# Moving the last scaling of the dense rows from VectorE to ScalarE in a four-layer graph kernel

## The chip, the cores and the metric

The kernel runs on one core of one Trainium2 chip. The metric is the device time of one execution in microseconds (us), from the program's start to its end on the chip; several executions are made and their median is taken. The core has five engines with their own instruction streams that meet only at semaphores: TensorE (PE in the profile, its weight loads PEld), VectorE (DVE), ScalarE (ACT), GpSimd (POOL) and SyncE (SP, which here only starts transfers). An engine works through its stream strictly in order; a wait holds everything behind it.

## What is computed

100,000 nodes have 48 features each, and 25,000 edges join them. Four graph layers run one after the other, each followed by adding its input and a layer norm over the 48 features:

```python
x = _layernorm(x + _L0_gnn_ref(x, edge_index, edge_weight))          # 10 propagation steps
x = _layernorm(x + _L1_gnn_ref(x, src, dst, edge_weight, W, bias))   # agg @ W + bias
x = _layernorm(x + _L2_gnn_ref(x, edge_index, W, b))                 # relu(agg @ W.T + b)
x = _layernorm(x + _L3_gnn_ref(x, ...))                              # gated messages, inner layer norm
```

Each layer sums messages of a node's edges. A node that starts no edge gets an empty sum, so its row goes through a fixed sequence: scale, add a constant row, norm, four times. The kernel calls these the dense rows: all 100,352 padded rows are computed as if they had no edge, written to `out`, and the rows of nodes with edges are scattered over them at the end.

## The kernel before

**Stages.** First the edges are sorted and ranked (to about 1,160 us in the trace), then seven bodies of the kind `FIRST` prepare the edge rows (to about 1,455 us). Then comes the stage that matters here: nine passes s = 0 to 8 over the edges that have to be propagated (kind `STEP` for s below 8, `LAST` for s = 8), and after each pass, and once ahead of the first, one side body (kind `SIDE1` for the first five, `SIDE3` for the last five). In this run a pass has two bodies, j = 0 and j = 1. After about 2,685 us three more layers over the edges follow; they touch no dense rows.

**Dense pairs.** The dense rows are cut into 28 pairs of units; a pair is 2 x 14 rows of 48 features on each of the 128 partitions, 128 x 1344 numbers of f32. Each of the 28 bodies of the middle stage carries one pair with it: pair 0 goes with the first side body, and then three with each pass: q = 3s+1 (j = 0), 3s+2 (j = 1) and 3s+3 (the side body). Pair and body are independent in their data; they share the engines, in an order that is written out by hand in each engine's stream.

**The stream of VectorE for one pair** is `dve_pair` (from L1832): messages of the body, the pair's first product (L1854, into `ut`), small 128x28 steps that find four nested norms, `finish` of the body's first chunk, the last centring of the rows (L1892), `carry`, `spread`, `finish_norm` of chunk 0; then the pair's last variance (L1899, L1900), a wait for ScalarE's square root, the reciprocal (L1902) and the scaling `udone = ut * reciprocal` (L1904), 1344 columns in one product; then `finish` and `finish_norm` of chunk 1. `finish` ends, except for `STEP`, in a sum (L1560) and a centring (L1561) of 672 columns.

**The stream of ScalarE** is `act_pair` (from L1204): copies of positions (`cont_s`, L1153) and of the 1792 columns `same_s` (L1167) that TensorE's products L2157 read; `pair_square` (L1210), loads of the next pair, square roots (L1214), `chunk_end` of chunk 0, the last root, a wait for `s_uo` and the transfer of `udone` to `out` (L1236, 672 KB), then `chunk_end` of chunk 1, which is empty for `STEP` and otherwise a square (L1121) and a root (L1126) per norm: one norm for `LAST`, two for `SIDE1` and `SIDE3`.

**Semaphores.** `s_uo` counts finished `udone` pairs; VectorE also waits for it ahead of the next pair's L1854, which overwrites `ut`. `s_uow` counts landed output transfers; it guards `udone`. `s_uvar` tells ScalarE that a variance is there, `ROOTS` = 5 times per pair. TensorE's `dense_dots` (L2110) and the tail products (L2147) stand ahead of its L2157 in the next body.

Of the kernel before, what the change touches and what calls it, by code (L numbers as in the profile page):

```python
# [19 lines left out]
CH = 14  # L20
CHUNKS = TILES // CH
# [20 lines left out]
UNITS = DROWS // CH  # L42

CHUNK_COUNTS = [22, 4, 10, 12, 12, 22, 17, 23]
UNIT_COUNTS = [6, 19]

ALU = mybir.AluOpType
ACT = mybir.ActivationFunctionType
# [69 lines left out]
def build(nc, node_table, x_dense, x_turned, edge_table, index_cols, src_cols, edge_rows, cf_in, ch_in, w1, b1, w2t, b2,  # L118
          g1t, gb1, g2t, gb2, embt, adaptt, gamma, beta, out):
    with ExitStack() as ctx:  # L120
# [3 lines left out]
        def sem(name):  # L124
            return ctx.enter_context(nc.semaphore(name))
# [57 lines left out]
        def arena16(at, n):  # L183
# [31 lines left out]
        us = early[:, at_c + 2 * P:at_c + 2 * P + 8 * 2 * CH].rearrange("p (k v t) -> p k v t", k=8, v=2)  # L215
# [56 lines left out]
        ux, ut, usq, udone = (unit[:, 2 * k * CH * F:2 * (k + 1) * CH * F].rearrange("p (v t c) -> p v t c", v=2, c=F)  # L272
                              for k in range(4))
# [12 lines left out]
        def bank(b, n=512, parts=P, at=0):  # L286
            return ps[0:parts, b * 512 + at:b * 512 + at + n]
# [32 lines left out]
        s_ucen, s_usq, s_uvar, s_usd = sem("s_ucen"), sem("s_usq"), sem("s_uvar"), sem("s_usd")  # L320
        s_cnt, s_rt = sem("s_cnt"), sem("s_rt")
        s_ux, s_uo, s_uow = sem("s_ux"), sem("s_uo"), sem("s_uow")
# [19 lines left out]
        EDGE_LN, ROOTS = 3, 5  # L342
# [6 lines left out]
        UOW_EDGES = CHUNKS * EDGE_LN * 16  # L349
# [22 lines left out]
        def step_kind(s):  # L372

            return LAST if s == STEPS else STEP
# [64 lines left out]
        def counted_units(j):  # L439

            return j * UNIT_COUNTS[0]

        def counted_pairs(q):

            e, d = UNIT_COUNTS
            return q * d + CHUNKS * e
# [66 lines left out]
        def cen_of_pair(q, k):  # L513

            return q * 2 + (CHUNKS * EDGE_LN + k)

        def root_of_pair(q, k):

            return q * ROOTS + (CHUNKS * EDGE_LN + k)

        def ln_of_chunk(kind, s, nb, j, u, l=0):

            return counted("norm", kind, s, nb, j) + (u * (PER_BODY["norm"][kind] // 2) + l)
# [476 lines left out]
        def _(act):  # L1000
# [142 lines left out]
            def load_pair(q):  # L1143
                act.dma_start(ux.rearrange("p v t c -> p (v t c)"),
                              x_dense[:, q * (2 * CH * F):(q + 1) * (2 * CH * F)]).then_inc(s_ux, 16)
                act.dma_start(xt[0:2 * F, :], x_turned[:, q * (CH * P):(q + 1) * (CH * P)]).then_inc(s_ux, 16)

            def positions(kind, s, j, b, u, first=False):

                if not first:  # L1150
                    act.wait_ge(s_agg[u], counted("body", kind, s, nb, j))
                    settled(act)
                nc.scalar.copy(cont_s[:, u, :], cont_m[:, bass.ds(b * (2 * P) + u * P, P)]).then_inc(s_conts[u], 1)  # L1153

            def sums(kind, s, j, b, u, first=False):

                m = counted("body", kind, s, nb, j)
                if not (first and u == 0):
                    act.wait_ge(s_agg[1 - u], m + u)
                settled(act)  # L1160
                if kind in THROUGH:
                    act.wait_ge(s_half, counted("half", kind, s, nb, j) + (u + 1))
                    nc.scalar.copy(aggt[:, 0:GC], ps[0:F, 0:GC]).then_inc(s_halfc, 1)
                    act.wait_ge(s_tail[u], m + 1)
                    nc.scalar.copy(aggt[:, GC:2 * GC], ps[0:F, 0:GC]).then_inc(s_aggt[u], 1)
                else:
                    nc.scalar.copy(same_s[:], same[:, bass.ds(b * (2 * CH * P) + u * CH * P, CH * P)]).then_inc(s_aggt[u], 1)  # L1167
# [36 lines left out]
            def act_pair(q, around):  # L1204

                kind, s, j, b = around

                def pair_square(l):
                    act.wait_ge(s_ucen, cen_of_pair(q, l) + 1)
                    nc.scalar.activation(usq, ut, ACT.Square).then_inc(s_usq, 1)  # L1210

                def pair_root(k, dst, src, eps):
                    act.wait_ge(s_uvar, root_of_pair(q, k) + 1)
                    nc.scalar.activation(dst, src, ACT.Sqrt, bias=eps, scale=1.0 / F).then_inc(s_usd, 1)  # L1214

                positions(kind, s, j, b, 0)
                positions(kind, s, j, b, 1)
                if kind not in THROUGH:
                    sums(kind, s, j, b, 0)
                pair_square(0)  # L1220
                if q + 1 < UNITS // 2:
                    load_pair(q + 1)
                pair_root(0, coefs[:, :, :, 0], us[:, 0], eps_c[:, 2:3])
                if kind in THROUGH:
                    sums(kind, s, j, b, 0)
                pair_root(1, us[:, 4], us[:, 2], qc[:, 3:4])
                pair_root(2, us[:, 5], us[:, 3], qc[:, 4:5])
                pair_root(3, us[:, 6], us[:, 2], eps_c[:, 0:1])
                sums(kind, s, j, b, 1)
                act.wait_ge(s_rest, q * 2 + 1)  # L1230
                nc.scalar.copy(coef_t.rearrange("p v c -> p (v c)"), bank(3, 2 * P, CH * BASIS)).then_inc(s_ctc, 1)
                pair_square(1)
                chunk_end(kind, s, j, 0)
                pair_root(4, us[:, 4], us[:, 0], 0.0)
                act.wait_ge(s_uo, q + (CHUNKS + 1))
                act.dma_start(out_dense[:, q * (2 * CH * F):(q + 1) * (2 * CH * F)], udone.rearrange("p v t c -> p (v t c)")).then_inc(s_uow, 16)  # L1236
                chunk_end(kind, s, j, 1)
# [6 lines left out]
            for s in range(STEPS + 1):  # L1244
                q, kind, t = s * PAIRS + 1, step_kind(s), s + 1
# [9 lines left out]
        def _(dve):  # L1255
            own, own_c, own_u = Chain(dve, s_own_v), Chain(dve, s_own_c), Chain(dve, s_own_u)
            v = nc.vector
# [511 lines left out]
            def edge_layer(j, l, first=False):  # L1769
# [7 lines left out]
                if l == EDGE_LN - 1:  # L1777
                    ins.then_inc(s_uo, 1)
                    assert own_u.k == UNIT_COUNTS[0], f"UNIT_COUNTS 0 counts {own_u.k}"
                else:  # L1780
# [51 lines left out]
            def dve_pair(q, around):  # L1832
# [7 lines left out]
                def rooted(k):  # L1840
                    dve.wait_ge(s_usd, root_of_pair(q, k) + 1)

                def flat(x):
                    return x.rearrange("p v t c -> p (v t) c")

                def per_node(x):
                    return x.rearrange("p v t -> p (v t)").unsqueeze(2).broadcast_to([P, 2 * CH, F])
# [51 lines left out]
                own_u.link(v.tensor_reduce(us[:, 0], usq, AX_X, ALU.add))  # L1899
                v.tensor_tensor(us[:, 0], us[:, 0], us[:, 7], ALU.add).then_inc(s_uvar, 1)  # L1900
                rooted(4)
                own_u.link(v.reciprocal(us[:, 1], us[:, 4]))  # L1902
                dve.wait_ge(s_uow, q * 16 + UOW_EDGES)
                v.tensor_tensor(flat(udone), flat(ut), per_node(us[:, 1]), ALU.mult).then_inc(s_uo, 1)  # L1904
                assert own_u.k == UNIT_COUNTS[1], f"UNIT_COUNTS 1 counts {own_u.k}"
                part(finish, 1)
                part(finish_norm, 1)
# [11 lines left out]
            for s in range(STEPS + 1):  # L1919
                q, kind, t = s * PAIRS + 1, step_kind(s), s + 1  # L1920
# [347 lines left out]
```

## Time and profile before

| | |
|---|---|
| median of 3 executions | 3178.01 us (3176.16 to 3178.84) |
| profiled execution, whole | 3173.9 us |
| its span, first to last instruction | 3172.3 us |
| TensorE busy | 2184.9 us, 69% |
| VectorE busy | 1979.7 us, 62% |
| GpSimd busy | 1748.0 us, 55% |
| ScalarE busy | 819.1 us, 26% |
| middle stage, 1460 to 2680 us: TensorE, VectorE, ScalarE busy | 958.8, 807.6, 276.9 us of 1220 |

Busy time is the sum of an engine's instructions. The chain of work is followed back from the last instruction, at each step to what released it; only what lies on it sets the end. In a timeline row, brackets give the engine's idle time ahead of the instruction and what ended it. PEclk is the granted TensorE clock in tenths of full speed, slice by slice.

### The profile page before, as it was taken

How to read it: one execution, taken by the hardware profiler on the slowest of the kernel's cores; microseconds unless marked ns; L12 is line 12 of the kernel's file. 1: busy time of each engine (PE TensorE's matmuls, PEld its weight loads, DVE VectorE, ACT ScalarE, POOL GpSimd, SP SyncE). 2: the span in 40 equal slices, each digit the busy share in tenths (PEclk: the TensorE clock that was granted, in tenths of full speed). 3: DMA queues.
4: the chain of work that ended last, by engine and by line, in shares of the span. 5: the costliest groups of instructions: out<-in, count | busy, mean ns of one | idle time of the engine just before them, and what ended most of it. 6: DMA issues, size and time to landing. Idle time of an engine off the chain costs nothing.

```text
span 3172.3 us, 46451 instructions
## 1 busy us (share of the span) xinstructions
PE 2184.9 (69%) x14158; PEld 1750.0 (55%) x14158; DVE 1979.7 (62%) x4318; ACT 819.1 (26%) x1652; POOL 1748.0 (55%) x1744
## 2 busy tenths in 40 slices
PE   7999578785798844556878778788697784534211
PEld 6777345553577744444667667666576564423211
DVE  7887788885355577775665665666767676222213
ACT  7777222321111122221222222222222121101000
POOL 7776167666767760004373563643735526677774
PEclk9999788887899955555555555555555555555555
DMA  2343244433633245444443434334444333322100
GB/s 64 68 100 89 68 109 106 109 103 88 185 74 83 61 106 146 113 149 126 143 127 115 142 104 148 114 109 137 117 131 124 96 99 81 97 59 61 23 25 9
DMA packets 261374, 318.16 MB, mean 100 GB/s; under 512 B 153330, under 2 KB 192612, under 8 KB 261094
## 3 DMA queue, kind: packets, MB, share of 16 engines
q1 hardware_dynamic: 164502, 187.62, 20.4%
q0 software_dynamic: 52416, 51.15, 8.4%
q10 hardware_dynamic: 44304, 77.63, 7.9%
q8 instruction: 63, 1.03, 0.1%
q14 instruction: 89, 0.73, 0.1%
HBM read 193.88 MB, written 126.49 MB: 101 GB/s over the span
## 4 chain that ended last, share of the span: by engine, by line
PE 45%; DVE 26%; issue 10%; POOL 8%; ACT 6%; DMA 3%; DVEq 1%; SPq 1%; POOLq 0%; ACTq 0%
PE ps L2157 9%; PE ps L1943 5%; PE ps L2170 4%; PE ps L2124 4%; POOL out L758 4%; PE ps L1952 3%; DVE same L1418 3%; PE ps L1959 3%; PE ps L2110 2%; PE ps L2145 2%; POOL mid L754 2%; DVE same L1295 2%; POOL shared L754 2%; DVE lns L1566 2%; PE ps L2049 2%
## 5 line engine op out<-in xcount | busy, mean ns | idle before, releaser
L754 POOL DMA_INDIRECT shared<-d_table,pidx x280 | 305.4, 1091 | 745.4 <-issue 460.4
L2157 PE MATMUL ps<-shared,same_s 128*128 128x48 f32 (+1 forms) x1792 | 408.7, 414 | 139.2 <-ACT same_s L1167 139.2
L2157 PEld LDWEIGHTS ps<-shared,same_s 128*128 128x128 f32 x1792 | 395.9, 331 | 159.9 <-issue 152.3
L754 POOL DMA_INDIRECT shared<-in_node_table,idx x392 | 411.3, 1049 | 132.0 <-issue 119.9
L754 POOL DMA_INDIRECT mid<-d_table,pidx x280 | 330.8, 1181 | 85.3 <-issue 85.3
L2147 PE MATMUL ps<-same,shared 128*48 (+3 forms) x1792 | 156.1, 220 | 310.7 <-DVE shared L1613 310.7
L2147 PEld LDWEIGHTS ps<-same,shared 128*48 128x48 f32 (+1 forms) x1792 | 150.8, 196 | 349.9 <-issue 349.6
L1952 PE MATMUL ps<-same 128*128 128x512 f16 (+1 forms) x1176 | 286.5, 409 | 75.4 <-DVE same L1408 44.6
L1943 PE MATMUL ps<-same 128*128 128x128 f16 x4116 | 247.2, 221 | 15.9 <-issue 8.7
L1943 PEld LDWEIGHTS ps<-same 128*128 128x128 f16 x4116 | 237.0, 99 | 31.0 <-issue 27.2
L758 POOL DMA_INDIRECT d_sorted<-shared,idx x196 | 216.5, 1105 | 66.0 <-issue 51.5
L1952 PEld LDWEIGHTS ps<-same 128*128 128x128 f16 x1176 | 126.6, 111 | 220.0 <-issue 121.5
L1295 DVE TENSOR_SCALAR same<-xt,early 128x896 f16<-128x896 f16 x588 | 223.0, 450 | 15.4 <-PE ps L1943 15.4
L2170 PE MATMUL ps<-cm,cont_s 14*128 14x336 f32 (+1 forms) x328 | 215.4, 808 | 0.0
L2145 PE MATMUL ps<-same,shared 128*48 128x128 f32 (+1 forms) x504 | 106.2, 396 | 141.8 <-DVE shared L1613 112.9
L2110 PEld LDWEIGHTS ps<-dots_r,xt 96*128 96x128 f32 x784 | 169.3, 331 | 49.1 <-issue 49.1
L1012 ACT ACTIVATE same<-xt,early 128x128 f16<-128x128 f16 x588 | 180.5, 388 | 33.0 <-PE ps L2007 25.1
L2110 PE MATMUL ps<-dots_r,xt 96*128 96x8 f32 x784 | 171.9, 362 | 23.2 <-DMA xt<-in_x_turned 23.0
L1121 ACT ACTIVATE late<-late 128x672 f32<-128x672 f32 x74 | 56.2, 760 | 508.0 <-DVE late L1561 486.3
L2145 PEld LDWEIGHTS ps<-same,shared 128*48 128x48 f32 x504 | 88.8, 186 | 165.5 <-issue 161.5
L1210 ACT ACTIVATE late<-late 128x1344 f32<-128x1344 f32 x56 | 74.1, 1323 | 303.7 <-DVE late L1892 175.0
L1301 DVE TENSOR_SCALAR same<-same,cf 128x896 f16<-128x896 f16 x392 | 148.2, 449 | 6.3 <-DMA same<-d_hilo 6.3
(306 smaller groups left out, 3980.7 us busy)
## 6 DMA issues: line engine op xcount, KB each, us to landing
same<-d_hilo SPq DMA_DIRECT2D x112, 224.0 KB, 3.5
d_table<-late SPq DMA_DIRECT2D x60, 343.0 KB, 2.3
late<-in_x_dense ACTq DMA_DIRECT2D x28, 672.0 KB, 4.7
xt<-in_x_turned ACTq DMA_DIRECT2D x28, 672.0 KB, 7.1
out<-late ACTq DMA_DIRECT2D x28, 672.0 KB, 3.6
shared<-d_y SPq DMA_DIRECT2D x46, 336.0 KB, 3.3
d_z<-late SPq DMA_DIRECT2D x46, 336.0 KB, 3.2
d_pref<-late SPq DMA_DIRECT2D x42, 343.0 KB, 2.8
```

The source lines that it names most:

```text
L754: pool.indirect_dma_start(dst, None, table, bass.IndirectOffsetOnAxis(ap=index, axis=0), bounds_check=rows - 1, oob_is_err=False).then_inc ...
L758: pool.indirect_dma_start(table, bass.IndirectOffsetOnAxis(ap=index, axis=0), src, None, bounds_check=rows - 1, oob_is_err=False).then_inc ...
L1012: ins = nc.scalar.activation(far16[h][:, k * P:(k + 1) * P], iota, ACT.Abs, bias=lo_n[:, at])
L1295: ins = v.tensor_scalar(ohh[h][:, k * BINS:(k + 1) * BINS], iota, hi_c[:, bass.ds(first_tile + k, 1)], None, ALU.is_equal)
L1301: ins = v.tensor_scalar(oht[h][:, b * GC:(b + 1) * GC], hi_b[h], cf[:, K_PART + b:K_PART + b + 1], None, ALU.is_equal)
L1943: ins = mm(ps[:, b * P:(b + 1) * P], ohh[h][:, k * BINS + b * P:k * BINS + (b + 1) * P], ohl[h][:, k * P:(k + 1) * P], start=False, stop=( ...
L1952: ins = mm(ps[:, (2 + 2 * h) * 512 + at:(2 + 2 * h) * 512 + at + w], tab[:, b * P:(b + 1) * P], oht[h][:, b * GC + at:b * GC + at + w], st ...
L2110: ins = mm(bank(2, 2 * DOTS, P, k * 2 * DOTS), xt[0:2 * F, k * P:(k + 1) * P], dots_r[:], start=True, stop=True)
L2145: ins = mm(ps[0:width, (k % GR) * P:(k % GR + 1) * P], msg, same[:, bass.ds(at, P)], start=True, stop=True)
L2147: ins = mm(bank(0, 1, width, u * CH + k), msg, same[:, bass.ds(at + (P - 1), 1)], start=True, stop=True)
L2157: mm(dst, same_s[:, k * P:(k + 1) * P], msg_f[:, u, k * width:(k + 1) * width], start=(k % GR == 0), stop=False)
L2170: ins = mm(bank(4 + 2 * u + half, GR * width), cont_s[:, u, :], cm[:, u, half * GR * width:(half + 1) * GR * width], start=False, stop=True)
```

## The change

VectorE no longer multiplies. It computes the reciprocal and signals it with a further count of `s_uvar` (six per pair instead of five, hence `var_of_pair`). ScalarE waits for it, waits for `s_uow`, and then runs 28 activations per pair, one for each 48 columns of `ut`: a copy with the node's reciprocal, a 128x1 column of `us`, as scale. The last of them counts `s_uo`, for which the output transfer (and VectorE's next pair) wait as before. The 28 stand behind `chunk_end` of chunk 0 and ahead of the transfer and `chunk_end` of chunk 1.

```diff
-UNIT_COUNTS = [6, 19]
+UNIT_COUNTS = [6, 18]

+        def var_of_pair(q, k):
+
+            return q * (ROOTS + 1) + (CHUNKS * EDGE_LN + k)

                 def pair_root(k, dst, src, eps):
-                    act.wait_ge(s_uvar, root_of_pair(q, k) + 1)
+                    act.wait_ge(s_uvar, var_of_pair(q, k) + 1)

                 chunk_end(kind, s, j, 0)
                 pair_root(4, us[:, 4], us[:, 0], 0.0)
+                act.wait_ge(s_uvar, var_of_pair(q, ROOTS) + 1)
+                act.wait_ge(s_uow, q * 16 + UOW_EDGES)
+                for w in range(2):
+                    for k in range(CH):
+                        ins = nc.scalar.activation(udone[:, w, k, :], ut[:, w, k, :], ACT.Copy, scale=us[:, 1, w, k:k + 1])
+                ins.then_inc(s_uo, 1)
                 act.wait_ge(s_uo, q + (CHUNKS + 1))
                 act.dma_start(out_dense[...], udone.rearrange("p v t c -> p (v t c)")).then_inc(s_uow, 16)
                 chunk_end(kind, s, j, 1)

                 rooted(4)
-                own_u.link(v.reciprocal(us[:, 1], us[:, 4]))
-                dve.wait_ge(s_uow, q * 16 + UOW_EDGES)
-                v.tensor_tensor(flat(udone), flat(ut), per_node(us[:, 1]), ALU.mult).then_inc(s_uo, 1)
+                v.reciprocal(us[:, 1], us[:, 4]).then_inc(s_uvar, 1)
```

## Rows read from the trace of the kernel before

**Rows 1.** The page: span, busy time, TensorE's clock by slice, the chain's shares.

```profile
span 3172.3 us, 46451 instructions
...
PE 2184.9 (69%) x14158; PEld 1750.0 (55%) x14158; DVE 1979.7 (62%) x4318; ACT 819.1 (26%) x1652; POOL 1748.0 (55%) x1744
...
PEclk9999788887899955555555555555555555555555
...
PE 45%; DVE 26%; issue 10%; POOL 8%; ACT 6%; DMA 3%; DVEq 1%; SPq 1%; POOLq 0%; ACTq 0%
```

**Rows 2.** Chain of work, side body after s = 3: start us, us, what.

```profile
2010.05 0.34 DVE early L1902
...
2014.77 0.87 DVE late L1561
...
2015.66 0.77 ACT late L1121
...
2023.15 0.86 DVE shared L1613
```

**Rows 3.** VectorE by form: line, operation, tiles, shapes, count | busy, mean ns.

```profile
L1904 DVE TENSOR_TENSOR late<-late,early 128x1344 f32<-128x1344 f32 x28 | 43.6, 1557 | 1.0
```

**Rows 4.** ScalarE's groups by form, same columns.

```profile
L1210 ACT ACTIVATE late<-late 128x1344 f32<-128x1344 f32 x56 | 74.1, 1323 | 303.7 <-DVE late L1892 175.0 <-DVE late L1854 128.7
L1043 ACT ACTIVATE same<-same,flag 128x128 f16<-128x128 f16 x196 | 60.3, 389 | 3.1
...
L1121 ACT ACTIVATE late<-late 128x672 f32<-128x672 f32 x74 | 56.2, 760 | 508.0 <-DVE late L1561 486.3 <-DVE late L1732 21.6
```

**Rows 5.** Timeline of ScalarE: start us, us, instruction; seven 128-column copies with scale.

```profile
121.34 2.15 ACT L1043 ACTIVATE same<-same,flag 128x128 f16<-128x128 f16 x7
123.41 2.14 ACT L1012 ACTIVATE same<-xt,early 128x128 f16<-128x128 f16 x7
```

**Rows 6.** Timeline of ScalarE where the pass s = 3 begins.

```profile
1895.52 0.48 ACT L1153 COPY cont_s<-cont_m 14x128 f32 x2
1895.90 1.68 ACT L1167 COPY same_s<-same 128x1792 f32 x1
```

**Rows 7.** Timeline of ScalarE, s = 3, j = 0 into j = 1.

```profile
1926.60 0.35 ACTq L1236 DMA_DIRECT2D out<-late  x1
1927.08 0.30 ACT L1153 COPY cont_s<-cont_m 14x128 f32 x1 [2.47 <-DVE late L1904]
...
1928.01 1.69 ACT L1167 COPY same_s<-same 128x1792 f32 x1
1935.23 1.32 ACT L1210 ACTIVATE late<-late 128x1344 f32<-128x1344 f32 x1 [5.54 <-DVE late L1854]
```

**Rows 8.** Timeline of VectorE, the same stretch.

```profile
1924.65 0.33 DVE L1902 RECIPROCAL early<-early 128x28 f32<-128x28 f32 x1 [0.29 <-ACT early L1214]
...
1927.66 0.86 DVE L1701 TENSOR_TENSOR late<-ps,coef 128x672 f32<-128x672 f32 x1 [1.09 <-PE ps L2170]
...
1933.64 1.55 DVE L1854 TENSOR_TENSOR late<-late,ps 128x1344 f32<-128x1344 f32 x1 [3.46 <-issue]
```

**Rows 9.** Timeline of TensorE, the same stretch.

```profile
1935.81 3.23 PE L2157 MATMUL ps<-shared,same_s 128*128 128x48 f32 x14
```

**Rows 10.** Timeline of VectorE, the `SIDE3` body after s = 5, then `LAST`.

```profile
2265.92 0.33 DVE L1902 RECIPROCAL early<-early 128x28 f32<-128x28 f32 x1 [0.29 <-ACT early L1214]
...
2572.64 0.33 DVE L1902 RECIPROCAL early<-early 128x28 f32<-128x28 f32 x1 [0.29 <-ACT early L1214]
```

**Rows 11.** Timeline of ScalarE, the same two bodies.

```profile
2271.31 0.76 ACT L1121 ACTIVATE late<-late 128x672 f32<-128x672 f32 x1 [5.42 <-DVE late L1561]
...
2578.04 0.76 ACT L1121 ACTIVATE late<-late 128x672 f32<-128x672 f32 x1 [5.43 <-DVE late L1561]
```

**Rows 12.** Chain of work, s = 5, into its side body.

```profile
2221.66 3.28 DMA d_z<-late
...
2225.47 3.41 DMA late<-d_gate
```

## The prediction, made before the changed kernel was run

> **What bounds the kernel now.** I read the page first [rows 1]: no engine is full. TensorE is busy for 69% of the span, VectorE for 62%, ScalarE for 26%, so the lightly loaded engine is given work. Shares don't decide here, since the chain of work alternates: TensorE holds 45% of it, VectorE 26%, ScalarE 6%. ScalarE's 6% are short hand-overs between two VectorE steps or between VectorE and TensorE, so the question is what stands behind the new work in ScalarE's stream at each of the 28 pairs. The pairs run in the middle stage, from about 1460 to 2685 us, where TensorE's granted clock is 0.5 of full in nearly every slice.
>
> Second, the chain at a side body's end [rows 2]. It runs through VectorE alone, with ScalarE as its servant: reciprocal L1902, the rows' scaling L1904, `finish` of chunk 1 with its centring L1561, at once ScalarE's square L1121, and so on until VectorE's message L1613 of the next pass, for which TensorE sits idle. A `LAST` body ends in the same way.
>
> Third, the same moment in a `STEP` body [rows 7 to 9]. There `chunk_end` is empty. VectorE waits after L1904 for TensorE, 1.09 us [rows 8], and the chain stays on TensorE, from L2170 of this body through L2110 and L2147 to L2157 of the next.
>
> So the 28 pairs are of two kinds. 16 go with `STEP` bodies (8 passes, j = 0 and 1). 12 have a `chunk_end` of chunk 1 behind them: 5 `SIDE1`, 5 `SIDE3`, 2 `LAST`.
>
> **Removed.** 28 products of 1557 ns, 43.6 us of VectorE [rows 3], with the self-wait between L1902 and L1904. In the 16 `STEP` pairs this is worth nothing: VectorE already waits 1.09 us for TensorE behind it [rows 8], and only waits longer. In the 12 others `finish` can start up to 1.56 us earlier. Whether that reaches the end depends on ScalarE.
>
> **Added on ScalarE.** Per pair 28 copies of 128x48 with a pointer as scale. The nearest row is the same operation with the same kind of scale at 128 columns in f16, L1043, 389 ns [rows 4]. Back to back, seven of them start at 121.34 and the next instruction at 123.41 [rows 5]: 2.07 / 7 = 0.296 us from start to start, so neighbours overlap by 0.093 us. A column costs (1323 - 760) / 672 = 0.84 ns in f32 (L1210 against L1121 [rows 4]). Eighty columns less make 0.067 us less: 0.322 us for one, 0.229 us from start to start. The 28 take 27 x 0.229 + 0.322 = 6.50 us. In all that is 182 us on ScalarE for 43.6 us off VectorE.
>
> The bounds of the spacing. Above: 0.296 us, if shortening an instruction doesn't shorten the spacing; the 28 then take 27 x 0.296 + 0.32 = 8.3 us. Below: 0.19 us, which is what two position copies without a pointer take, (1895.90 - 1895.52) / 2 [rows 6]; then 27 x 0.19 + 0.29 = 5.4 us. I take 0.229, because it comes from the same operation with the same operands and the columns' price is measured; the copies below lack the pointer.
>
> The Trainium skill, page "ScalarE: Activation LUTs", section "Rules for kernel authors", says to put a plain multiplication on VectorE and not on ScalarE. It speaks against this change. The rows agree in that the work grows fourfold, 1.56 us against 6.50; but the rule says nothing of whether the growth is paid. By the whole of it on the path, 28 x (6.50 - 1.56), the sum would be +138 us; the rows below say it isn't.
>
> **The `STEP` pairs: hidden.** Take pass 3, j = 0. L1902 ends at 1924.98 [rows 8]. The copies run from 1925.0 to 1931.5. The output transfer, issued at 1926.60 before, goes out at 1931.52. From that issue to the start of `same_s` there were 1.41 us, with both position copies between (1926.60 to 1928.01 [rows 7]); so `same_s` starts at 1932.93 at the latest and ends at 1934.62. TensorE's L2157 reads it at 1935.81 [rows 9]: 1.2 us to spare. VectorE's next L1854, which now waits for `s_uo` from ScalarE, runs at 1933.64 [rows 8], 2.1 us after the copies. ScalarE's next own work, L1210 at 1935.23 [rows 7], finds it free by 0.6 us. The cover is TensorE's L2110 and L2147. Cost 0. If the copies took 8.3 us, L1210 would be 1.2 us late and `same_s` 0.6 us late, so up to 1.2 x 16 = 19 us more. Where j = 1 is followed by a side body, ScalarE's stream is the same or lighter ahead of L1210.
>
> **The 12 others: paid.** Behind the wait for the reciprocal stand, in this order, the 28 copies, the transfer, and L1121, for which VectorE waits (L1566). Before, from the end of L1902 to the start of L1121:
> - `SIDE1`: 2010.39 to 2015.66, 5.27 us [rows 2]
> - `SIDE3`: 2266.25 to 2271.31, 5.06 us [rows 10, 11]
> - `LAST`: 2572.97 to 2578.04, 5.07 us [rows 10, 11]
>
> After: 0.02 us to see the semaphore (L1561 ends at 2015.64, L1121 starts at 2015.66 [rows 2]), 6.50 of copies, 0.02 for the wait on their own end, 0.48 from the transfer's issue to the next instruction (1926.60 to 1927.08 [rows 7]): 7.02 us. VectorE's part is by then ready, 1.5 us earlier than before, and waits. L1121 is late by 1.75 us in `SIDE1`, 1.96 in `SIDE3` and 1.95 in `LAST`. What is late next is everything behind, since the chain runs on through L1566 to L1613 and TensorE.
>
> Sum: 5 x 1.75 + 5 x 1.96 + 2 x 1.95 = 22.5 us. Each microsecond in the length of the 28 copies is worth 12 us. Bounds: with 5.4 us, 22.5 - 12 x 1.1 = +9; with 8.3 us, 22.5 + 12 x 1.8 = +44, with the 19 of the `STEP` pairs +63. The profiled execution took 3173.9 us whole, so 3196.4 after; the median of the runs is 4.1 us above that execution, and 3178.0 + 22.5 = **3200.5 us**.
>
> **Other terms, costed at nothing.** The output transfer leaves 4.9 us later. It is issued ahead of the next pair's first step (L1854, 1933.64 [rows 8]), and the next copies, which wait for `s_uow`, come only at that pair's end. After pass 4 and later its new place falls on two transfers of the chain, the 3.28 us write of `d_z` and the 3.41 us read of `d_gate` [rows 12], 5 times. If the 672 KB held each up by half, it would be 3.3 us each time, 17 in all.
>
> **The rivals.**
> 1. The copies space out as the 128-column ones do, 0.296 us: +44 to +63, 3222 to 3241. For it: no row has pointer-scaled copies of 48 columns. Against: the columns' price holds from 672 to 1344 columns, and shorter instructions are closer together in rows 6. Chance 0.10.
> 2. The copies are nearly free for the path, and the shorter VectorE chain wins: faster than before. Place: the 12 ends. L1121 can start when both L1561 and the transfer's issue are through. It decides at a length of 5.06 - 0.52 = 4.5 us, a spacing of 0.156 us; from there down to 3.0 us the gain grows to 1.56 x 12 = 19 us, 3159. It needs less than the 0.19 of the pointer-free copies, for which no row speaks. Chance 0.02.
> 3. Between these: a spacing at or under 0.19, 3187 or less but still not faster: 0.05, of which 0.03 lie within the bound of no change.
> 4. The moved transfer collides with those of the chain: 3204 to 3217. Chance 0.06.
> 5. The clock: TensorE's longer idle at 12 places lets its clock rise or moves a stretch in which it is high. The page has it at 0.5 in almost the whole stage [rows 1], with idle ends at every side body already in it, so 2 us more there should change nothing. Chance 0.03, either way, some 10 us.
>
> My forecast, the copies at about 0.23 us and paid 12 times, has 0.74, with 3194 to 3207 as its own range.
>
> **How the numbers follow.** A difference of 0.2%, 6.4 us, is about what a measurement of this kernel can tell from none. Only a copy length under 5.0 us would bring the time under 3184.4. So faster 0.02, same 0.03, slower 0.95. The range reaches from just above the lower bound's 3187 to some way into rival 1 and over rival 4: 3189 to 3215.
>
> **What would show it.** Right: L1904 gone; a ScalarE group of 784 copies, near 0.32 us each; L1121 behind them in 12 bodies with ScalarE's own line or nothing as its releaser, and VectorE's L1566 waiting some 4 us there; L2157 of the next `STEP` body still right behind L2147; TensorE's idle before L2147 at a pass's start grown by about 1.8 us. Wrong: a group mean of 0.389; L1854 or L2157 waiting for ScalarE in `STEP` bodies; longer landings of `d_gate`.

## The result, and the profile after

The changed kernel took 3209.9 us in the median of four runs (3205.4 to 3210.3), beside 3178.4 us for the kernel before (four runs, 3176.2 to 3180.8). The ratio is 1.0096, with a 95% interval of 1.0078 to 1.0113: slower by 31.5 us. A second measurement, beside runs of its own of the kernel before, gave 3206.5 us (6 runs) against 3182.6 (17 runs), ratio 1.0068 [1.0052, 1.0084]: slower by 24 us. The forecast was 3200.5, that is +22.5 us, with 3189 to 3215 as its range. The profiled execution of the changed kernel took 3205.4 us, its span 3203.8.

The page of the changed kernel answers to [rows 1]: busy time of each engine, then the shares of the chain.

```profile
PE 2196.9 (69%) x14158; PEld 1759.0 (55%) x14158; DVE 1937.1 (60%) x4290; ACT 998.1 (31%) x2436; POOL 1725.0 (54%) x1744
...
PE 47%; DVE 26%; issue 9%; ACT 9%; POOL 5%; DMA 3%; DVEq 1%; SPq 1%; ACTq 0%; POOLq 0%
```

VectorE lost 42.6 us of work and ScalarE gained 179. Its share of the chain rose from 6% to 9%. ScalarE is busy for 31% of the span, and the kernel is slower all the same.

ScalarE's new group by form (count | busy us, mean ns | idle before), beside [rows 4]:

```profile
L1243 ACT ACTIVATE late<-late,early 128x48 f32<-128x48 f32 x784 | 179.7, 320 | 11.1 <-DVE early L1912 11.1
```

A copy of 48 columns takes 320 ns; 322 had been worked out. (The lines have shifted: L1243 is the copies, L1246 the output transfer, L1125 the square that was L1121, L1214 the one that was L1210, L1912 the reciprocal that was L1902; VectorE's lines are ten higher, TensorE's eight.)

The chain of work of the changed kernel in the side body after s = 3, the place of [rows 2]: start us, us, what.

```profile
2025.08 0.34 DVE early L1912
2025.42 0.02 issue
2025.44 6.42 ACT late L1243 x28
2031.87 0.02 issue
2031.89 0.35 ACTq L1246
2032.24 0.05 issue
2032.29 0.77 ACT late L1125
2033.06 0.02 issue
2033.08 0.86 DVE lns L1576
```

This is the change's price in nine lines. The chain used to go from the reciprocal through six VectorE instructions (the scaling and `finish`) to the square. Now it goes through the 28 copies, then through the issue of the transfer, and only then reaches the square. From the reciprocal's end to the square's start it takes 2032.29 - 2025.41 = 6.88 us, where it took 5.27. VectorE meanwhile does its part of `finish` and stops. Two of its timeline rows there (start us, us, instruction, [idle before it <- what ended that]):

```profile
2028.29 0.86 DVE L1571 SCALAR_TENSOR_TENSOR late<-lns,late 128x672 f32<-128x672 f32 x1
2033.08 0.85 DVE L1576 TENSOR_REDUCE lns<-late 128x14 f32<-128x672 f32 x1 [3.93 <-ACT late L1125]
```

The centring L1571 now starts 3.21 us after the reciprocal and not 4.72, so the 1.5 us are saved. They are then waited away: 3.93 us for the square, where the same wait was 0.83 us in the kernel before:

```profile
2016.46 0.85 DVE L1566 TENSOR_REDUCE lns<-late 128x14 f32<-128x672 f32 x1 [0.83 <-ACT late L1121]
```

### The profile page after: what moved, and what is told of

Same layout as the page of the kernel before. It is cut to its first block, busy times and chain, and to the rows that moved or that the text cites. A ratio compares the mean times of both kernels' runs of the same rounds, so it can differ in the third digit from the quotient of the medians.

```text
span 3203.8 us, 47207 instructions
## 1 busy us (share of the span) xinstructions
PE 2196.9 (69%) x14158; PEld 1759.0 (55%) x14158; DVE 1937.1 (60%) x4290; ACT 998.1 (31%) x2436; POOL 1725.0 (54%) x1744
## 4 chain that ended last, share of the span: by engine, by line
PE 47%; DVE 26%; issue 9%; ACT 9%; POOL 5%; DMA 3%; DVEq 1%; SPq 1%; ACTq 0%; POOLq 0%
PE ps L2165 9%; PE ps L1951 5%; PE ps L2178 4%; PE ps L2132 4%; PE ps L1960 3%; DVE same L1428 3%; PE ps L2153 3%; PE ps L1967 3%; POOL out L762 2%; PE ps L2118 2%; PE ps L2163 2%; ACT late L1243 2%; DVE lns L1576 2%; DVE same L1305 2%; PE ps L2057 2%
## 5 line engine op out<-in xcount | busy, mean ns | idle before, releaser
L2155 PE MATMUL ps<-same,shared 128*48 (+3 forms) x1792 | 156.1, 220 | 326.4 <-DVE shared L1623 326.4
L758 POOL DMA_INDIRECT mid<-d_table,pidx x280 | 309.6, 1106 | 85.4 <-issue 85.4
L2155 PEld LDWEIGHTS ps<-same,shared 128*48 128x48 f32 (+1 forms) x1792 | 150.8, 196 | 365.6 <-issue 365.3
L1951 PEld LDWEIGHTS ps<-same 128*128 128x128 f16 x4116 | 237.3, 99 | 31.2 <-issue 27.4
L1125 ACT ACTIVATE late<-late 128x672 f32<-128x672 f32 x74 | 56.2, 760 | 445.9 <-DVE late L1571 419.0
L1243 ACT ACTIVATE late<-late,early 128x48 f32<-128x48 f32 x784 | 179.7, 320 | 11.1 <-DVE early L1912 11.1
```

What stands on the lines that cost most here:

```text
L758: pool.indirect_dma_start(dst, None, table, bass.IndirectOffsetOnAxis(ap=index, axis=0), bounds_check=rows - 1, oob_is_err=False).then_inc ...
L1243: ins = nc.scalar.activation(udone[:, w, k, :], ut[:, w, k, :], ACT.Copy, scale=us[:, 1, w, k:k + 1])
L1951: ins = mm(ps[:, b * P:(b + 1) * P], ohh[h][:, k * BINS + b * P:k * BINS + (b + 1) * P], ohl[h][:, k * P:(k + 1) * P], start=False, stop=( ...
L2155: ins = mm(bank(0, 1, width, u * CH + k), msg, same[:, bass.ds(at + (P - 1), 1)], start=True, stop=True)
```

## The experiments

To find out where the time comes from, each kernel's 28 pairs are compared with those of before. I take the start of the last reciprocal of each pair, kernel minus before, and its growth from one pair to the next. A growth that follows a pair with a `chunk_end` is the price of that end. A growth between j = 0 and j = 1 is the price of a `STEP` pair. A growth into a side body belongs to that body. All columns refer to the profile of before that stands ahead of the prediction. The last side body, with the twelfth end, lies behind the last reciprocal, in the tail. In the sixth column two of the eight values are left out: in the kernels with copies in all 28 pairs the first and the seventh grew by 0.06 and 0.33 us, for which no cause was found, and the two of e8_38 are given below.

| kernel | after the 5 `SIDE1` ends | after the first 4 `SIDE3` ends | after the 2 `LAST` ends | j = 0 to 1, most of 8 | in the `SIDE1` bodies of s = 0 to 3 | in the next 4 side bodies, sum | start, tail |
|---|---|---|---|---|---|---|---|
| changed | 1.57 1.58 1.56 1.59 1.39 | 1.79 1.79 1.79 1.75 | 1.43 1.47 | 0.0 | 1.67 3.22 1.53 1.15 | 0.9 | 1.2, 3.8 |
| changed, second profile | 1.57 1.59 1.56 1.56 1.39 | 1.80 1.79 1.79 1.76 | 1.43 1.52 | 0.0 | 2.21 2.21 0.87 1.67 | 0.8 | 1.7, 1.1 |
| changed, third profile | 1.66 1.58 1.54 1.58 1.38 | 1.79 1.79 1.81 1.76 | 1.42 2.13 | 0.0 | -1.38 1.79 1.42 3.17 | 1.5 | 0.8, 1.9 |
| before, second profile | near 0 | near 0 | -0.02 -0.31 | 0.0 | 3.15 0.07 -0.12 0.24 | 1.1 | 1.9, 3.4 |
| before, third profile | near 0 | near 0 | -0.04 -0.24 | 0.0 | 3.14 0.00 -0.09 0.11 | 1.3 | 4.7, 6.2 |
| e1_step_only | -0.01 -0.01 -0.02 -0.02 -0.22 | 0.17 -0.02 -0.01 -0.05 | -0.39 -0.24 | 0.0 | 0.11 0.05 0.16 0.10 | 1.6 | 10.3, 3.3 |
| e2_ends_only | 1.59 1.58 1.57 1.59 1.38 | 1.81 1.82 1.81 1.77 | 1.44 1.83 | 0.0 | 1.95 1.82 1.62 1.68 | 1.0 | 9.5, 3.8 |
| e3_spread | -1.61 -1.53 -1.55 -1.54 -1.69 | -1.52 -1.49 -1.52 -1.58 | -1.24 -0.04 | 0.0 | 3.18 0.43 1.70 2.39 | 1.0 | 3.7, -0.5 |
| e4_wide | -1.02 -1.01 -1.04 -1.01 -1.21 | -0.80 -0.81 -0.81 -0.84 | -1.16 -0.20 | 0.0 | 1.24 1.25 1.24 0.13 | 4.8 | -0.4, 0.3 |
| e5_vector_delay | 1.50 1.48 1.78 1.44 1.25 | 1.45 1.45 1.44 1.40 | 1.09 1.56 | 0.0 | 3.16 0.99 1.68 2.20 | 0.8 | 2.0, 3.2 |
| e7_once_4 | 6.50 -0.02 0.31 -0.02 -0.21 | -0.02 -0.03 -0.02 -0.05 | -0.38 -0.28 | 0.0 | 1.44 3.14 2.92 0.06 | 0.7 | -4.8, 1.2 |
| e11_spread_again | -1.60 -1.54 -1.53 -1.54 -1.74 | -1.53 -1.53 -1.54 -1.57 | -1.24 -0.05 | 0.0 | 2.08 2.31 1.48 1.63 | 0.6 | 1.7, 6.0 |
| e8_38 | 3.42 3.42 3.40 3.43 3.22 | 3.64 3.64 3.64 3.60 | 3.27 3.28 | 0.15 | 3.19 3.12 2.91 3.16 | 3.8 | 2.4, 3.7 |

### The copies in the `STEP` pairs alone, and at the 12 ends alone

The pairs are split in two kernels. Only those in a list are scaled by ScalarE; the others keep VectorE's product, with its wait for the earlier transfer.

```diff
+COPIED = [q for q in range(28) if q not in (0, 3, 6, 9, 12, 15, 18, 21, 24, 25, 26, 27)]
...
+                if q in COPIED:
+                    act.wait_ge(s_uvar, var_of_pair(q, ROOTS) + 1)
+                    act.wait_ge(s_uow, q * 16 + UOW_EDGES)
+                    for w in range(2):
+                        for k in range(CH):
+                            ins = nc.scalar.activation(udone[:, w, k, :], ut[:, w, k, :], ACT.Copy, scale=us[:, 1, w, k:k + 1])
+                    ins.then_inc(s_uo, 1)
```

For the ends alone the list is turned round.

> The 16 pairs in STEP bodies are scaled by ScalarE as in the change, the 12 others by VectorE as before. Theory A (only the 12 pairs with a norm of chunk 1 behind the copies pay): no difference, ratio 0.999 to 1.001. Rival B (the copies cost by their number, through an instruction supply, a memory port or the later output transfer): 16/28 of 31 us, +18 us, ratio 1.006.

> The reverse: copies on ScalarE only in the 12 pairs of SIDE1, SIDE3 and LAST bodies. Theory A: the whole loss of the change, +31 us, ratio 1.010. Rival B: 12/28 of it, +13 us, ratio 1.004.

With the 16 `STEP` pairs alone: 3181.0 us (12 runs) against 3179.3 (25 runs of before), ratio 1.0007 [0.9995, 1.0019]. Its group of 448 copies is there, 102.7 us of new work on ScalarE for 24.9 us less on VectorE, and nothing comes of it. With the 12 ends alone: 3208.6 us (5 runs), ratio 1.0085 [1.0070, 1.0101], +29 us, as much as the whole change within the noise. Rival B's +18 us for the first and +13 us for the second lie outside their intervals. The split of the pairs into 16 hidden and 12 paid holds. The changed kernel shows why, in the pair of [rows 7 to 9]; first ScalarE, then TensorE:

```profile
1938.92 6.42 ACT L1243 ACTIVATE late<-late,early 128x48 f32<-128x48 f32 x28 [0.40 <-DVE early L1912]
1945.36 0.35 ACTq L1246 DMA_DIRECT2D out<-late  x1
...
1946.24 1.68 ACT L1171 COPY same_s<-same 128x1792 f32 x1
1949.13 1.32 ACT L1214 ACTIVATE late<-late 128x1344 f32<-128x1344 f32 x1 [1.22 <-DVE late L1864]
```

```profile
1947.38 2.40 PE L2155 MATMUL ps<-same,shared 128*48 x28
1949.71 3.22 PE L2165 MATMUL ps<-shared,same_s 128*128 128x48 f32 x14
```

`same_s` ends at 1947.92 and TensorE reads it at 1949.71, 1.8 us later, right behind its own L2155. ScalarE sits idle for another 1.22 us before L1214. Nobody waits for the copies.

### Copies of twice the width, and ten copies more

To price the length itself, one kernel scales the rows of two nodes at a time, 14 copies of 96 columns. Both take the first node's reciprocal deviation; every second node's own is left out.

```diff
-                    for k in range(CH):
-                        ins = nc.scalar.activation(udone[:, w, k, :], ut[:, w, k, :], ACT.Copy, scale=us[:, 1, w, k:k + 1])
+                    for k in range(0, CH, 2):
+                        ins = nc.scalar.activation(udone[:, w, k:k + 2, :], ut[:, w, k:k + 2, :], ACT.Copy, scale=us[:, 1, w, k:k + 1])
```

> 14 copies of 96 columns per pair instead of 28 of 48; two neighbouring nodes get the first one's scale, which leaves out every second node's own deviation. Length of the copies 14 x 0.269 + 0.09 = 3.9 us instead of 6.4. Theory A: the norm of chunk 1 starts at 3.9 + 0.5 us after the reciprocal, earlier than the 5.27 and 5.06 us of before: 5 x 0.9 + 7 x 0.7 = -9 us, ratio 0.997. If the loss of the change hung on something other than the length (the order in the stream, the semaphores, the transfer), it would stay above 1.005.

The other splits ten of the 28 copies of each pair into two of 24 columns, so that a pair has 38 copies.

```diff
-                        ins = nc.scalar.activation(udone[:, w, k, :], ut[:, w, k, :], ACT.Copy, scale=us[:, 1, w, k:k + 1])
+                        parts = 2 if w == 0 and k < 10 else 1
+                        for c in range(0, F, F // parts):
+                            ins = nc.scalar.activation(udone[:, w, k, c:c + F // parts], ut[:, w, k, c:c + F // parts], ACT.Copy,
+                                                       scale=us[:, 1, w, k:k + 1])
```

> The change with 10 of the 28 copies of a pair cut into two halves of 24 columns: 38 copies, same result. Length 6.42 + 20 x 0.209 - 10 x 0.229 = 8.3 us. The 12 ends are 1.9 us later again, +23 us beyond the change, so +50 to +54 against before. In STEP bodies from j = 0 into j = 1 the square of the next pair has 1.22 us of idle ahead of it and becomes 0.7 us late, but same_s only 0.1 us: up to 0.7 x 8 = +5 us if VectorE has no reserve behind it, about 0 if it has. Rival (the cover in STEP bodies is thinner than read): more than +60 us.

The first took 3176.6 us (12 runs) against 3179.3, ratio 0.9989 [0.9979, 0.9998], -3 us where -9 had been expected; the second 3236.5 us (6 runs) against 3182.6, ratio 1.0146 [1.0118, 1.0174], +54 us. Their timelines of ScalarE: two rows of the wide copies in the side body after s = 3, then three of the 38 copies in a `STEP` body.

```profile
2009.83 3.82 ACT L1243 ACTIVATE late<-late,early 128x96 f32<-128x96 f32 x14 [0.39 <-DVE early L1912]
2014.08 0.76 ACT L1125 ACTIVATE late<-late 128x672 f32<-128x672 f32 x1 [0.43 <-ACT late L1243]
```

```profile
1951.23 8.26 ACT L1245 ACTIVATE late<-late,early 128x24 f32<-128x24 f32 x38 [0.40 <-DVE early L1915]
...
1960.40 1.68 ACT L1171 COPY same_s<-same 128x1792 f32 x1
1961.99 1.32 ACT L1214 ACTIVATE late<-late 128x1344 f32<-128x1344 f32 x1
```

With lengths of 3.82, 6.42 and 8.26 us the price of an end after `SIDE1` is -1.0, +1.6 and +3.4 us: a microsecond of copies is a microsecond of path, 12 times. The length at which an end would cost nothing is 6.42 - 1.58 = 4.8 us after `SIDE1` and 6.42 - 1.79 = 4.6 us after `SIDE3`; for the latter the prediction had 4.5. With 38 copies the cover in the `STEP` pairs is used up. ScalarE has no idle time left between `same_s` and L1214. Six of the eight j = 0 pairs now cost about 0.15 us each, the other two 0.68 and 0.51. That is well under the 1.2 that the prediction had as its upper bound for copies of 8.3 us: `same_s` ends at 1962.08, and TensorE's group that reads it begins at 1962.23, 0.13 us behind the end of its own previous one.

In both kernels the later side bodies grew as well, by 4.8 and 3.8 us in sum. That growth is in two transfers of the chain, the write of `d_z` and the read of `d_gate` in the side bodies after s = 4 to 7. The output transfer of the pair j = 1 leaves ahead of them, at another time in each kernel:

| kernel | output transfer issued, us after the pair's last reciprocal | writes of `d_z`, four passes | reads of `d_gate` | sum |
|---|---|---|---|---|
| before | 1.95 | 3.48 3.28 3.09 3.10 | 3.55 3.41 3.45 3.25 | 26.6 |
| before, second profile | 1.95 | 3.40 3.34 3.44 3.36 | 3.49 3.49 3.63 3.75 | 27.9 |
| e4_wide | 4.22 | 4.57 3.74 3.77 4.28 | 3.64 3.44 3.35 4.63 | 31.4 |
| changed | 6.81 | 2.70 2.69 2.70 2.68 | 4.02 4.43 4.28 4.14 | 27.6 |
| e8_38 | 8.66 | 2.96 2.69 2.68 2.68 | 5.60 4.58 4.03 5.20 | 30.4 |

The two transfers after s = 7 in the chains of e4_wide and e8_38:

```profile
2478.38 4.28 DMA d_z<-late
...
2483.55 4.63 DMA late<-d_gate
```

```profile
2526.99 2.68 DMA d_z<-late
...
2530.57 5.20 DMA late<-d_gate
```

The write starts 5.25 us after the reciprocal. With 14 wide copies the output transfer lands at 7.3 to 8.2 us, while `d_z` is written; with 38 copies it lands only at 13.6 to 15.1 us and is under way while `d_gate` is read. So the time at which the output transfer leaves goes with which of the two is slow, and the two make up the whole growth, 31.4 - 26.6 and 30.4 - 26.6 us. (The third profile of before has 28.1 us, so some 1.5 us of a difference can be chance.) The splits say the same: with copies at the ends alone the transfer leaves at 1.95 us and the writes take 3.3 to 3.7 us; with copies in the `STEP` pairs alone it leaves as in the changed kernel and they take 2.7 to 2.8. This is part of why the wide copies gained less than the 9.9 us of their ends in the table; the `SIDE1` bodies took some of the rest.

### A delay of the same size with ScalarE left alone

Only the twelve ends get a delay, in the kernel before: VectorE does the product a second time, into a tile that nobody reads.

```diff
                 v.tensor_tensor(flat(udone), flat(ut), per_node(us[:, 1]), ALU.mult).then_inc(s_uo, 1)
+                if q in (0, 3, 6, 9, 12, 15, 18, 21, 24, 25, 26, 27):
+                    v.tensor_tensor(flat(usq), flat(ut), per_node(us[:, 1]), ALU.mult)
```

> The kernel before, with one more VectorE product of 1344 columns (1.56 us, its result unused) behind the last scaling in the 12 pairs of SIDE1, SIDE3 and LAST bodies. ScalarE's stream is untouched. Lateness alone, 12 x 1.56 = +19 us. Theory C (the rest of the change's loss is TensorE's fast stretches in the SIDE1 bodies falling elsewhere once a pass has another length, whatever made it so): in the profile each SIDE1 body of s = 0 to 3 is 1 to 3 us longer between the reciprocal of the pair before and its own, +24 us or so in all. Rival D (the rest comes from ScalarE's copies themselves): +19 us, and those bodies are as long as before within 0.2 us.

3203.1 us (6 runs) against 3182.6 (17 runs), ratio 1.0058 [1.0042, 1.0075], +20.5 us. The product costs 1.55 us, twelve of them 18.6. The table shows 1.44 to 1.50 us at most of the ends, and beside them a growth inside the `SIDE1` bodies like the changed kernel's, 8.0 us in this profile. So this growth needs neither ScalarE's work nor its queue nor the moved transfer. It came with this delay of VectorE as with the copies. The time alone does not decide between the two theories, since the interval, +13 to +24 us, holds both +19 and +24; the profile does, and it is one profile.

### What grows inside the `SIDE1` bodies

The growth is TensorE's. Its timeline in the side body after s = 3, in the kernel before:

```profile
1975.03 3.07 PE L2145 MATMUL ps<-same,shared 128*48 128x128 f32 x14 [2.73 <-ACT same_s L1163]
1979.28 1.73 PE L2155 MATMUL ps<-w_sb,same_s 48*128 48x48 f32 x14 [1.18 <-ACT same_s L1165]
1982.29 3.19 PE L2155 MATMUL ps<-w_sb,same_s 48*128 48x48 f32 x14 [1.10 <-DVE cm L1651]
```

And in the changed kernel:

```profile
1988.91 2.63 PE L2153 MATMUL ps<-same,shared 128*48 128x128 f32 x14 [2.73 <-ACT same_s L1167]
1992.77 3.19 PE L2163 MATMUL ps<-w_sb,same_s 48*128 48x48 f32 x14 [1.23 <-ACT same_s L1169]
1997.32 3.19 PE L2163 MATMUL ps<-w_sb,same_s 48*128 48x48 f32 x14 [1.10 <-DVE cm L1661]
```

The waits are alike, but the second group of 14 matmuls takes 3.19 us and not 1.73. The first took 0.44 us less than before. From start to start the steps are 3.86 and 4.55 us where they were 4.25 and 3.01, and -0.39 and +1.54 make the 1.15 us of this body in the table. Four stretches of the kernel before show the reason: us, then busy time of each engine, and behind them TensorE's granted clock.

```profile
1974.00:1978.00 4.00, 2.97 (x14) 2.68 (x14) 0.00 (x0) 0.88 (x2) 2.99 (x3) 0.52 0.98 273
1978.00:1982.00 4.00, 2.01 (x17) 1.74 (x16) 2.02 (x8) 1.22 (x2) 2.99 (x3) 0.91 0.15 19
1982.00:1986.00 4.00, 3.71 (x15) 3.55 (x16) 2.17 (x11) 0.64 (x2) 3.04 (x4) 0.50 0.12 16
1992.00:2000.00 8.00, 6.31 (x40) 4.81 (x40) 6.09 (x11) 1.77 (x4) 6.48 (x6) 1.00 0.11 15
```

The page's slices of 80 us read 5 all through this stage, but inside them there are short stretches at full clock (1.0, the level of 2.4 GHz) among the rest at half of it (0.5, 1.2 GHz). A group of 14 matmuls inside such a stretch takes 1.7 us instead of 3.2. Where it falls on a group that the chain waits for, it is worth 1.5 us. In the body after s = 1 of the changed kernel, which grew by 3.22 us, two groups take 3.19 us, L2163 as above and this later one; in the kernel before they took 1.73 and 1.70:

```profile
1747.32 3.19 PE L2153 MATMUL ps<-same,shared 128*48 128x128 f32 x14 [1.08 <-ACT same_s L1167]
```

With 38 copies both groups take 3.19 us in all four bodies, which is their growth of 2.9 to 3.2 us each.

One more profile of the kernel before shows that the kernel itself does not fix the place. There, in the side body after s = 0, a group ran at 3.19 us that had taken 1.73 in the first profile:

```profile
1602.36 3.19 PE L2155 MATMUL ps<-w_sb,same_s 48*128 48x48 f32 x14 [1.18 <-ACT same_s L1165]
```

To see whether one shift of the phase is enough, four linked products are added to the first pair of the kernel before, and nothing else.

```diff
+                for _ in range(4 if q == 0 else 0):
+                    own_u.link(v.tensor_tensor(flat(usq), flat(ut), per_node(us[:, 1]), ALU.mult))
```

> The kernel before, with four such VectorE products (4 x 1.59 = 6.3 us) once, in pair 0 only. If TensorE's fast stretches follow a grid in absolute time, a single shift moves them in all SIDE1 bodies of s = 0 to 3, which then differ by 1 to 3 us each. If they follow what the pass itself does, only the body of s = 0 may change and the time is +6.3 us.

3186.2 us (12 runs) against 3182.6, ratio 1.0012 [0.9999, 1.0025]. The delay of 6.50 us shows once, after the first pair. In this profile three of the four bodies grew too, by 1.44, 3.14 and 2.92 us, and the fourth did not. So the place of the stretches can be another after a single shift. Neither expectation came out whole: not all four bodies changed, and more than the first did. The runs do not show this growth as a habit either: +3.7 us, at most +8, where the delay is 6.5 us already.

Last, both kernels were profiled again, since a single profile can't tell a kernel's habit from an execution's chance.

> The changed kernel again beside these, as the scale for the others: +28 to +32 us, ratio 1.009 to 1.010.

> The kernel before, a second profile. Theory C (the SIDE1 bodies of s = 0 to 3 are 1 to 3 us longer in the change because a pass has another length): here they are as long as in the first profile of before, within 0.2 us, as in the run with ScalarE's copies in STEP bodies only. Theory E (their length varies from execution to execution with where TensorE's fast stretches fall, and the first profile of before caught the short form in all four): some of them are 1 to 3 us longer here, with the same instructions.

> The same once more, for a third profile of the kernel before. Theory C: all four within 0.2 us of the first. Theory E: lengths spread by 1 to 3 us, and the span follows them.

> The changed kernel, a third profile. The 12 ends cost what they did, 1.57 after SIDE1, 1.79 after SIDE3, 1.4 after LAST. Theory C: the SIDE1 bodies are 1.0 to 3.2 us longer than in before again. Theory E: they are spread like those of before, and need not be longer.

The three profiles of before sum to 0, 3.3 and 3.2 us in these four bodies, with the whole difference in the body after s = 0. The three of the changed kernel sum to 7.6, 7.0 and 5.0. (The runs of the changed kernel among these gave +24 us, not the +28 to +32 expected.) In the bodies after s = 1, 2 and 3, the kernels that keep the length of a pass (two more profiles of before, and the one with the `STEP` pairs alone) lie within 0.25 us of the first profile in 9 of 9; the three profiles of the changed kernel are 0.87 to 3.22 us longer in 9 of 9. So the body after s = 0 behaved as theory E says, and the other three as theory C says. The mean growth against before is 6.5 - 2.2 = 4.3 us. What sets the rhythm of the fast stretches stays open: a changed length of the pass goes with it, but so did the single shift in one profile, which grew two of these three bodies with the delay in the first pass alone.

### A version that is faster than both

The copies only hurt because they stand ahead of the squares. VectorE's chain leaves ScalarE idle between a square and its root, and between a root and the next square. One kernel puts shares of the copies there and issues the transfer behind the last copies.

```diff
+                shares = {STEP: (28,), SIDE1: (14, 3, 8, 3), SIDE3: (14, 3, 11, 0), LAST: (15, 3, 10)}[kind]
+                copies(shares[0])
+                for l in range(norms):
+                    n = ln_of_chunk(kind, s, nb, j, 1, l)
+                    square(n)
+                    copies(shares[2 * l + 1])
+                    root(n, 3 if kind == LAST else 0)
+                    if 2 * l + 2 < len(shares):
+                        copies(shares[2 * l + 2])
```

> All 28 pairs on ScalarE, but in the 12 the copies are cut into shares that fill ScalarE's waits: 14 (LAST 15) ahead of the square L1121, 3 between square and root, the rest behind the root, and the transfer goes out after the last root. Theory A: nothing is late any more and VectorE's shorter chain shows, about 1.5 us in each of 12 bodies: -18 us, 3160, ratio 0.994. Rival B (cost by number): as the change, +31 us or somewhat less. If the TensorE clock in the SIDE1 bodies falls otherwise than before, some 5 us either way on top.

> The kernel with the copies cut into shares, again, timed beside before: -11 to -18 us, ratio 0.994 to 0.997. In the profile each of the 12 ends is 1.2 to 1.6 us earlier, 0 in the one ahead of the last side body; SIDE1 bodies anywhere from 0 to +3 us.

3168.7 us (7 runs) against 3179.3, ratio 0.9964 [0.9951, 0.9976]; repeated, 3167.9 us (5 runs) against 3178.5 (9 runs), ratio 0.9964 [0.9950, 0.9978]. This is 11 us faster than before, where 18 had been expected at first. Beside the +24 and +31 us of the plain order of the change it is 35 to 42 us faster. ScalarE's timeline in the side body after s = 3:

```profile
2015.62 3.26 ACT L1246 ACTIVATE late<-late,early 128x48 f32<-128x48 f32 x14 [0.39 <-DVE early L1927]
2019.36 0.76 ACT L1125 ACTIVATE late<-late 128x672 f32<-128x672 f32 x1 [0.48 <-DVE late L1586]
2020.03 0.77 ACT L1246 ACTIVATE late<-late,early 128x48 f32<-128x48 f32 x3
2021.04 0.31 ACT L1130 ACTIVATE lns<-lns,eps_c 128x14 f32<-128x14 f32 x1 [0.25 <-DVE lns L1591]
2021.25 1.90 ACT L1246 ACTIVATE late<-late,early 128x48 f32<-128x48 f32 x8
2023.51 0.76 ACT L1125 ACTIVATE late<-late 128x672 f32<-128x672 f32 x1 [0.37 <-DVE late L1757]
```

Every square and root still waits some tenths for VectorE, so no share is too long. The square starts 3.78 us after the reciprocal's end, not 5.27 or 6.88. The table has -1.5 to -1.7 us at nine ends and -1.24 at the first of `LAST`. After the second `LAST` end it has -0.04, where -1.2 would be expected. The gain is there and is lost again in the read of `d_gate` behind it:

```profile
2622.47 4.97 DMA late<-d_gate
```

It takes 4.97 us in both profiles of this kernel and 3.84, 3.59 and 3.65 in the three of before. The output transfer now leaves 3.1 us ahead of it and not 10.7, so it is probably the same overlap as above; no run tests it alone. The sum over the 11 ends in the table is -15.3 us. The four `SIDE1` bodies give 7.7 us back, against 2.2 on the mean of before.

## Why the prediction was right, point by point

**The copies.** 0.229 us from start to start had been worked out, with 6.50 us for 28. Measured: 6.42 us, (6.42 - 0.32) / 27 = 0.226. Taking the price of a column off the 128-column copy was the right working, and both bounds, 5.4 and 8.3 us, were far off. Rivals 1, 2 and 3 fall with this number. One slip beside it: by the prediction's own sum a length under 5.2 us, not 5.0, would bring the time under 3184.4.

**The `STEP` pairs.** Costed at nothing, measured at nothing: ratio 1.0007 with these alone.

**The ends.** 1.75 us for `SIDE1`, 1.96 for `SIDE3` and 1.95 for `LAST` had been worked out. The gap from the reciprocal to the square is 6.88 us and not 7.02, since the copies are 0.08 us shorter and the next instruction follows the transfer's issue after 0.40 us and not 0.48. The prices are then 1.61 and 1.82. The table has 1.57, 1.79 and 1.45. The fifth `SIDE1` end (1.39) and the first of `LAST` (1.43) stay 0.2 and 0.4 us under that. In e1_step_only and e7_once_4, where nothing changed at these two ends, the table has -0.2 and -0.4 as well, while the second and third profile of before have 0.04 at most. So it is a habit of the kernel before that every other kernel lacks. After the fifth `SIDE1` end VectorE waits as in the row below, and in the first `LAST` body it waits 2.97 us for TensorE at L1701, where the changed kernel has 2.61. Both waits are in all three profiles of before; their cause is not known. The second `LAST` end is lower by 0.2 to 0.3 us in the later profiles of before too, so this part belongs to the first profile.

```profile
2022.37 0.86 DVE L1574 TENSOR_TENSOR shared<-late,lns 128x672 f32<-128x672 f32 x1 [0.22 <-DVE lns L1573]
```

Summed, 7.7 after `SIDE1`, 7.1 after `SIDE3`, 2.9 after `LAST` and some 1.8 in the tail (an estimate; the gap from reciprocal to square grew there from 5.07 to 6.94 us) make 19.5 us, where 22.5 had been summed.

**The moved transfer.** Rival 4 put 3.3 us on a collision with the write of `d_z` and the read of `d_gate`. The changed kernel's chain there, beside [rows 12]:

```profile
2239.32 2.69 DMA d_z<-late
...
2242.54 4.43 DMA late<-d_gate
```

Together they are 7.12 us against 6.69. One came out shorter and one longer, and the side bodies from there on grew by 0.9 us in all against up to 1.3 in unchanged kernels. So the transfer does bear on both, as the table of the copies' lengths shows. In three profiles of the changed kernel the writes take 2.7 to 2.9 us and the reads 3.8 to 4.6, in three of before 3.1 to 4.0 and 3.3 to 3.8. Over the passes s = 4 to 7 that sums to 27.6, 27.4 and 28.2 us against 26.6, 27.9 and 28.1. At this length of the copies it cancels, and the 3.3 us a pass of rival 4 did not come; nothing in the prediction said that it would cancel. At 4.22 and 8.66 us it cost 3 to 5 us.

**The clock.** This is the step that failed, and it was a mis-sized term. Rival 5 said that 2 us more of idle time "should change nothing", because the page has 0.5 in almost every slice. By these traces a slice of 80 us hides stretches of a few microseconds at full clock. With the delay at the ends they fell elsewhere, at a price of some 4.3 us on the mean of three profiles each. With it, 19.5 + 4.3 = 23.8 us, near the 24 of the second measurement and under the 31.5 of the first. So the forecast of +22.5 is close to these 23.8 partly by luck: two errors of opposite sign, 3.0 and 4.3 us, nearly cancel. The other 8 us of the first measurement are not accounted for; its interval begins at +24.8. With 3209.9 the time lies inside the stated range of 3189 to 3215, but above the 3194 to 3207 that the prediction gave to its own mechanism, and in the stretch of rival 4, whose price did not come.

**The base.** The profiled execution of before lies 4.1 us under its median, and the second and third profile were 8.9 and 14.7 us longer in span than the first. Most of that is the stages ahead of the first pair and behind the last (1.9 and 3.4, then 4.7 and 6.2 us). The spans of the three profiles of each kernel average 3201.6 and 3180.2 us, 21.4 apart. A comparison of single profiles is no better than this; the growth from pair to pair, which repeats within 0.1 us at most of the ends, is.

**The rule.** The Trainium skill, page "ScalarE: Activation LUTs", section "Rules for kernel authors", puts a plain multiplication on VectorE. By the trace the work grew from 1.56 to 6.42 us a pair, so the rule is right about the work. It decided the sign at the 12 ends in the order of this change, and it decided nothing in the 16 hidden pairs. With the same 784 copies in ScalarE's gaps, the kernel is 0.36% faster than with the product on VectorE.

## What to carry to other kernels

Idle time of an engine is not by itself room for work: look at what stands behind the new work in that engine's own stream and who waits for it. 28 copies ahead of a square cost 1.6 us of path each time; the same copies split around the squares and roots gave 1.5 us back. A transfer that is moved with the work can land on others of the chain, and its place counts: at three issue times the same two transfers, in four passes, took 31.4, 27.6 and 30.4 us. When a change shifts a chain on TensorE, compare the growth from one loop body to the next over several profiles of both kernels, since short clock stretches that the page's slices average away are worth as much as a whole instruction.

## What the hardware showed that I had not expected

Inside slices that the page reports as 0.5 there are stretches of some microseconds at a granted clock of 1.00, with 14 matmuls in 1.73 us and not 3.19. They fall in other places when something else in the pass is delayed, and even two profiles of one kernel differ by 3.15 us in one body, nearly all of it in two groups of 14 matmuls. Copies of 24, 48 and 96 columns with a pointer as scale took 299, 320 and 360 ns, so doubling the columns from 48 added only an eighth; 14 copies of twice the width took 3.82 us and not 6.42.
